# Queries of three head groups as float32r products, with the order of masks, outputs and loads changed

### Which function is being tuned?

```python
def attention(x, context, mask, Wq, Wkv, Wproj, bproj):      # 16 heads of 32
    q = (x @ Wq).reshape(B, N, H, d).transpose(0, 2, 1, 3)
    k, v = ...                                               # from context @ Wkv, 128 rows
    attn = jnp.einsum('bhnd,bhmd->bhnm', q, k) * scale
    attn = jnp.where(mask[:, None, :, :], neg, attn)
    attn = softmax1(attn)                                    # softmax with one extra zero logit
    return merge(jnp.einsum('bhnm,bhmd->bhnd', attn, v)) @ Wproj + bproj

def ffn(x, W, b, ids, weights):                              # 8 of 32 adapters, 512 x 512 each
    out = jnp.einsum('k,kod,bsd->bso', weights, W[ids], x)
    return out + jnp.einsum('k,ko->o', weights, b[ids])

x = x + tanh(g_xattn[0]) * attention(layernorm(x), ctx_1024, mask, ...)
x = x + tanh(g_ffn[0]) * ffn(layernorm(x), ...)
```

### Which lines change?

Queries of groups 1 to 3 are three float32r products (high by high, high weights by low tokens, low weights by high tokens) in place of one float32 product. ScalarE makes the high parts of the weights, VectorE those of the tokens and all low parts. The high and low buffers are shared with those of the adapter stage. The first masks take the place of five filler products. Values are computed from the first group on, group 0's numerators and sums ahead of the last scores, group 1's numerators and sums ahead of the last subtraction; the bias product goes to another bank. `third` is loaded ahead of `wv`, and `wproj` after adapter 4 instead of adapter 1. Adapter 4 is scaled by ScalarE and added by GpSimd instead of VectorE, and adapter 6 is scaled ahead of the copy of the bias.

```diff
-        O_BANK = (b6[:], b4[:], sc[:, 0, :], b6[:])
-        Z_BANK = (b7[:], b5[:], sc[:, 1, :], b7[:])
+        XT_BANK = (b6[:], b7[:], b6[:], b7[:])
+        K_BANK = (b5[:, 256:256 + M], b6[:, 0:M], b6[:, M:2 * M], b6[:, 2 * M:3 * M])
+        O_BANK = (b6[:], b4[:], b5[:], sc[:, 0, :])
+        Z_BANK = (b7[:], b7[:], sc[:, 1, :], b7[:])
...
+            sp.dma_start(third_sb[:], third).then_inc(third_in, 16)
             sp.dma_start(wv_sb[:], wv).then_inc(wv_in, 16)
-            sp.dma_start(third_sb[:], third).then_inc(third_in, 16)
             sp.dma_start(bias_p[:], bproj.partition_broadcast(P)).then_inc(bias_in, 16)
-            sp.wait_ge(w_in[1], 16)
+            sp.wait_ge(w_in[4], 16)
...
-            for n, k in enumerate((6, 7)):
+            for n, k in enumerate((4, 6, 7)):
                 pool.wait_ge(scaled, 3 + n)
...
+            def high_queries(a, groups, ready):
+                act.wait_ge(ready, 16)
+                part = slice((groups[0] - 1) * KB * P, groups[-1] * KB * P)
+                nc.scalar.copy(hi_1536[:, part], a).then_inc(wq_hi_ready, len(groups))
...
             keep_q0(0)
+            high_queries(second_sb[:, 3 * KB * P:4 * KB * P], (1,), second_in)
             keep_q0(1)
+            high_queries(third_sb[:], (2, 3), third_in)
             keep_q(1)
+            keep_k(1)
             exponentials(0, A)
-            keep_k(1)
             exponentials(0, B)
             keep_k(2)
             padding(0)
...
             keep_q(2)
             exponentials(1, A)
             exponentials(1, B)
+            padding(1)
+            act.wait_ge(v_mm, 1)
+            nc.scalar.activation(v_sb[:], b7[:], ACT.Copy, scale=tanh_g[:, 0:1]).then_inc(v_ready, 1)
+            scale_adapter(4)
+            keep_q(3)
             keep_k(3)
-            padding(1)
-            keep_q(3)
             exponentials(2, A)
             exponentials(2, B)
             padding(2)
             scale_adapter(5)
-            act.wait_ge(v_mm, 1)
-            nc.scalar.activation(v_sb[:], b7[:], ACT.Copy, scale=tanh_g[:, 0:1]).then_inc(v_ready, 1)
+            scale_adapter(6)
             act.wait_ge(bias_mm, 1)
-            nc.scalar.copy(bias_f[:], b6[:]).then_inc(bias_f_ready, 1)
+            nc.scalar.copy(bias_f[:], b4[:]).then_inc(bias_f_ready, 1)
             exponentials(3, A)
             exponentials(3, B)
             padding(3)
-            scale_adapter(6)
             scale_adapter(7)
 
...
+            def low_xt(i):
+
+                dve.wait_ge(xt_ready, 2 * i + 2)
+                nc.vector.tensor_copy(xt_hi[:, :, half(i)], xt[:, :, half(i)]).then_inc(xt_hi_ready, 1)
+                dve.wait_ge(xt_hi_ready, i + 1)
+                nc.vector.tensor_tensor(xt_lo[:, :, half(i)], xt[:, :, half(i)], xt_hi[:, :, half(i)].bitcast(F32),
+                                        ALU.subtract).then_inc(xt_lo_ready, 1)
+
+            def low_queries(a, groups):
+                dve.wait_ge(wq_hi_ready, groups[-1])
+                part = slice((groups[0] - 1) * KB * P, groups[-1] * KB * P)
+                nc.vector.tensor_tensor(lo_1536[:, part], a, hi_1536[:, part].bitcast(F32),
+                                        ALU.subtract).then_inc(wq_lo_ready, len(groups))
...
+            low_xt(0)
+            low_xt(1)
+            low_queries(second_sb[:, 3 * KB * P:4 * KB * P], (1,))
             dve.wait_ge(blank_ready, 2)
             dve.wait_ge(mix_ready, 1)
             quarter_maxima(0)
             maxima(0)
+            low_queries(third_sb[:], (2, 3))
...
-            add_adapter(4, 0)
+            invert_sums(0)
             quarter_maxima(3)
             maxima(3)
             divide(0)
-            add_adapter(4, 1)
+            invert_sums(1)
             divide(1)
+            invert_sums(2)
             divide(2)
+            invert_sums(3)
             divide(3)
-            add_x1(0)
             add_pool_sum(0)
             add_pool_sum(1)
+            add_x1(0)
             add_x1(1)
...
+            def queries(g, steps):
+
+                for step in steps:
+                    product, k = step // KB, step % KB
+                    if step == 0:
+                        pe.wait_ge(xt_hi_ready, 2)
+                        pe.wait_ge(wq_hi_ready, g)
+                        if g >= 2:
+                            pe.wait_ge(q_ready, g - 1)
+                    if step == KB:
+                        pe.wait_ge(xt_lo_ready, 2)
+                    if step == 2 * KB:
+                        pe.wait_ge(wq_lo_ready, g)
+                    last = mm(b4[:], (WQ_LO if product == 2 else WQ_HI)[g][:, k, :], (xt_lo if product == 1 else xt_hi)[:, k, :],
+                              start=(step == 0), stop=(step == 3 * KB - 1))
+                    if step == 3 * KB - 1:
+                        last.then_inc(q_mm, 1)
+
...
-            def outputs(g):
-                pe.wait_ge(exp_ready, 2 * g + 2 if g != 2 else 2 * GROUPS - 1)
+            def numerators(g):
                 if g == 0:
+                    pe.wait_ge(exp_ready, 2)
                     pe.wait_ge(v_ready, 1)
+                    pe.wait_ge(k_ready, GROUPS)
+                if g == 1:
+                    pe.wait_ge(exp_ready, 4)
                     pe.wait_ge(bias_f_ready, 1)
-                if g == 1:
-                    pe.wait_ge(q_ready, GROUPS - 1)
+                if g == 2:
+                    pe.wait_ge(exp_ready, 6)
                     pe.wait_ge(max_x_ready, GROUPS)
                 if g == 3:
-                    pe.wait_ge(o_ready, 1)
+                    pe.wait_ge(exp_ready, 8)
                 for j in range(HG):
                     at = D * (HG * g + j)
-                    mm(O_BANK[g][rows(j), :], v_sb[:, at:at + D], PROBS[g][:, j, :], start=True, stop=True,
-                       skip_group_check=True)
+                    last = mm(O_BANK[g][rows(j), :], v_sb[:, at:at + D], PROBS[g][:, j, :], start=True, stop=True,
+                              skip_group_check=True)
+                last.then_inc(num_mm, 1)
+
+            def sums(g, columns):
+                if g == 1:
+                    pe.wait_ge(exp_ready, 4)
+                    pe.wait_ge(z_x_ready, 1)
+                if g == 3:
+                    pe.wait_ge(z_x_ready, 2)
+                if g == 2:
+                    pe.wait_ge(exp_ready, 7)
                 for j in range(HG):
-                    last = mm(Z_BANK[g][rows(j), :], ones[:, 0:D].bitcast(F32), PROBS[g][:, j, :], start=True,
+                    last = mm(Z_BANK[g][rows(j), columns], ones[:, 0:D].bitcast(F32), PROBS[g][:, j, columns], start=True,
                               stop=True, skip_group_check=True)
-                last.then_inc(pv_mm, 1)
+                if columns.stop == TOK:
+                    last.then_inc(sum_mm, 1)
+
+            ALL = slice(0, TOK)
...
-            keep_busy(2)
+            pe.wait_ge(mask_ready, 1)
+            pe.wait_ge(eye_ready, 1)
+            masks((0, 1))
             transpose_x(1)
-            keep_busy(3)
+            masks((2, 3))
...
-            masks((0, 1))
             queries_0(1, range(KB))
-            masks((2, 3))
             scores(0)
 
-            pe.wait_ge(second_in, 16)
-            queries(1, (0, 1, 2))
+            queries(1, range(10))
             turn(0)
-            queries(1, (3,))
+            queries(1, (10, 11))
+            keys(1)
             pe.wait_ge(ones_ready, 1)
             subtract_maxima(0)
-            keys(1)
+            keys(2)
+            values(0, (0,))
             pe.wait_ge(exp_ready, 1)
             masks((0, 1))
-            keys(2)
+            values(0, (1,))
             pe.wait_ge(exp_ready, 2)
             masks((2, 3))
             scores(1)
 
-            queries(2, (0, 1, 2))
+            queries(2, range(11))
             turn(1)
-            queries(2, (3,))
+            queries(2, (11,))
+            values(1, (0, 1))
             subtract_maxima(1)
-            keys(3)
+            values(2, (0, 1))
+            values(3, (0,))
             pe.wait_ge(exp_ready, 3)
             masks((0, 1))
-            values((0,))
+            values(3, (1,))
             pe.wait_ge(exp_ready, 4)
             masks((2, 3))
             scores(2)
 
-            queries(3, (0, 1, 2))
+            queries(3, range(11))
             turn(2)
-            queries(3, (3,))
+            queries(3, (11,))
+            keys(3)
             subtract_maxima(2)
-            values((1,))
+            numerators(0)
+            sums(0, half(0))
             pe.wait_ge(exp_ready, 5)
             masks((0, 1))
-            values((2,))
+            sums(0, half(1))
             pe.wait_ge(exp_ready, 6)
             masks((2, 3))
             scores(3)
 
-            values((3,))
-            pe.wait_ge(k_ready, GROUPS)
+            pe.wait_ge(q_ready, GROUPS - 1)
             pe.wait_ge(b_in, 16)
             pe.wait_ge(mix_cols_ready, 1)
```

(98 more changed lines are left out.)

### Where does the old version spend its time?

The page is one execution under the profiler, slowest core; times in us unless marked ns, Lnnn a source line. Parts: engine busy times, 40 slices in busy tenths (PEclk is TensorE's granted clock), DMA queues, the critical chain, the costliest instruction groups (busy, mean ns, idle before and its releaser), DMA issues.

```text
span 88.2 us, 1017 instructions; the slowest of 8 cores (85.8 to 88.2 us)
## 1 busy us (share of the span) xinstructions
PE 81.8 (93%) x363; PEld 43.2 (49%) x363; DVE 56.7 (64%) x92; ACT 32.9 (37%) x45; POOL 41.5 (47%) x47
## 2 busy tenths in 40 slices
PE   3999799999899989998997999999999999999970
PEld 3777687734373444342332222324444437778860
DVE  2017671028503799979997359999759999974530
ACT  4101835110489057006567039930000683551200
POOL 2008380674089969220300000599976388698000
PEclk9999999999999999999999579999999999999999
DMA  0899999999999899999999100000000000005142
GB/s 9 208 266 270 318 297 327 295 276 362 307 320 327 260 349 279 331 327 357 249 319 405 52 0 4 0 0 0 0 0 0 0 0 0 0 0 196 42 155 90
DMA packets 3204, 15.43 MB, mean 175 GB/s; under 512 B 376, under 2 KB 760, under 8 KB 1792
## 3 DMA queue, kind: packets, MB, share of 16 engines
q0 software_dynamic: 1184, 8.41, 29.4%
q1 hardware_dynamic: 1872, 6.82, 25.0%
q10 hardware_dynamic: 144, 0.15, 0.7%
HBM read 14.32 MB, written 1.05 MB: 174 GB/s over the span
## 4 chain that ended last, share of the span: by engine, by line
DMA 43%; PE 42%; ACT 3%; POOL 3%; issue 3%; SPq 1%; DVE 0%; POOLq 0%
DMA adapter<-in_ffn_w,w_index 28%; DMA second_sb<-in_second 15%; PE sc L592 8%; PE b L592 8%; PE sc L704 7%; PE b L704 7%; PE b L578 4%; PE b L581 4%; POOL adapter L200 2%; ACT adapter L293 2%; PE b L498 1%; POOL b_rows L224 1%; PE sc L498 1%; PE sc L578 1%; PE sc L581 1%
## 5 line engine op out<-in xcount | busy, mean ns | idle before, releaser
L373 DVE TRANSPOSE_TENSOR_REDUCE quarter_max<-sc 128x64 f32<-128x2048 f32 x4 | 9.3, 2314 | 10.5 <-PE sc L551 10.4
L250 POOL TENSOR_TENSOR adapter<-adapter 128x1024 f32<-128x1024 f32 x2 | 4.7, 2369 | 13.6 <-ACT adapter L293 13.6
L408 DVE SCALAR_TENSOR_TENSOR adapter<-adapter,mix 128x1024 f32<-128x1024 f32 x8 | 10.8, 1395 | 0.0
L200 POOL DMA_INDIRECT adapter<-in_ffn_w,w_index x7 | 7.9, 1132 | 6.0 <-DMA second_sb<-in_second 2.7
L601 PE MATMUL b<-shift_row 128*128 128x512 f32 x25 | 9.2, 533 | 1.4 <-DVE shift_row L436 1.4
L365 DVE BATCH_NORM_STATS2 bn<-x_sb 128x6 f32<-128x512 f32 x8 | 5.5, 692 | 6.2 <-DMA x_sb<-in_x 6.0
L276 ACT ACTIVATE probs<-x_sb,shift,rstd 128x512 f32<-128x512 f32 x4 | 3.3, 818 | 13.2 <-POOL shift L208 13.2
L206 POOL TENSOR_TENSOR rstd<-var_eps,minus_half 128x1 f32<-128x1 f32 x8 | 5.6, 698 | 5.5 <-DVE var_eps L369 5.4
L601 PEld LDWEIGHTS b<-shift_row 128*128 128x128 f32 x25 | 6.5, 270 | 3.0 <-DVE shift_row L436 1.4
L526 PE MATMUL b<-xt,third_sb 128*128 128x512 f32 x16 | 7.6, 606 | 0.0
L592 PE MATMUL sc<-wp_sb,o_sb 128*128 128x512 f32 x16 | 7.6, 605 | 0.0
(11 more groups left out here) (104 smaller groups left out, 143.3 us busy)
## 6 DMA issues: line engine op xcount, KB each, us to landing
x_sb<-in_x SPq DMA_DIRECT2D x2, 512.0 KB, 7.0
second_sb<-in_second SPq DMA_DIRECT2D x1, 1024.0 KB, 12.9
wv_sb<-in_wv SPq DMA_DIRECT2D x1, 1024.0 KB, 16.9
wp_sb<-in_wproj SPq DMA_DIRECT2D x1, 1024.0 KB, 11.1
first_sb<-in_first SPq DMA_DIRECT2D x1, 768.0 KB, 9.8
out<-x_sb SPq DMA_DIRECT2D x3, 256.0 KB, 2.1
third_sb<-in_third SPq DMA_DIRECT2D x1, 512.0 KB, 17.7
bias_p<-in_bproj SPq DMA_DIRECT2D x1, 256.0 KB, 19.9
```

The lines of the kernel that those rows point to most:

```text
L200: nc.gpsimd.indirect_dma_start(out=adapter[k], out_offset=None, in_=ffn_w, in_offset=bass.IndirectOffsetOnAxis(ap=w_index[:, k:k + 1], axi ...
L250: nc.gpsimd.tensor_tensor(adapter[5][:, columns_of(i)], adapter[5][:, columns_of(i)], adapter[k][:, columns_of(i)], ALU.add).then_inc(pool ...
L373: nc.vector.tensor_reduce(quarter_max[:, :, 0:TB], sc[:].rearrange("p h (b i) -> p h b i", i=BLOCK), AX.X, ALU.max, apply_transpose=True). ...
L408: nc.vector.scalar_tensor_tensor(out=adapter[0][:, part], in0=adapter[k][:, part], scalar=mix[:, k:k + 1], in1=adapter[0][:, part], op0=AL ...
```

### How fast was the old version?

| what | value |
|---|---|
| median of 3 runs (range) | 91.02 us (89.89 to 91.16) |
| the profiled execution: its own time; span of its slowest core, 4 | 90.64 us; 88.2 us |
| spans of the 8 cores | 85.8 to 88.2 us |
| busy: PE, DVE, ACT, POOL | 93%, 64%, 37%, 47% |
| last loads in flight until | about 50 us, at about 320 GB/s |
| `wp_sb` (1 MB), issue to landing | 11.1 us |
| granted TensorE clock, core 4, 48 to 52 us; later stretches to 85 us | 0.57; 1.00 |
| core 7 (span 86.3 us): start of the last exponentials | 50.26 us, against 52.22 us on core 4 |
| scores of groups 0 to 3 begin, core 4 | 18.00, 26.76, 35.39, 44.02 us |

### What happened to the run time?

The kernel now needs 3.8% less time.

| | before | changed |
|---|---|---|
| median of 4 runs each (range) | 90.45 us (89.84 to 91.16) | 86.94 us (86.51 to 87.65) |
| ratio, 95% interval | | 0.9616 (0.9503 to 0.9730) |
| profiled execution: own time; span of its slowest core | 90.64; 88.2 us | 87.09; 85.3 us |
| busy PE, DVE, ACT, POOL | 93, 64, 37, 47% | 90, 71, 43, 52% |

What follows compares the result with a forecast made beforehand. It took a loop of latencies to bound the score cycles, and TensorE, never free, everything from 48 us on. Tail 1.9 plus subtraction 0.9 less bubbles 0.3 gave 2.5 us, so 88.5 us, range 86.7 to 90.6.

Steps and rivals of the forecast that it cites:

- The tail, 1.9 us less 0.3 us of bubbles: Behind the last subtraction: group 1's numerators and sums fall away, 1.00 and 0.86 us; bubbles in reordered outputs take back 0.3.
- The subtraction, 0.8 to 1.1 us sooner: Last subtraction, before at 51.70 us: starts at about 50.6 behind the bias copy, 1.1 sooner; near 0.8 where loads are quicker.
- The cycle stays near 8.7 us: While scores are made: each group's cycle waits for VectorE and ScalarE, so it stays near 8.7 us.
- float32r frees about 1 us a group that the loop does not want: Queries: 3.9 us a group as float32, 2.85 for float32r products; room filled with values, group 0's outputs and sums.
- Early masks bring nearly nothing: Start of the kernel: the first scores still wait for the copy of the queries, so early masks gain nearly nothing.
- The loads, about 3 us sooner: With the projection's 1 MB held back, adapter 4, before at 41.7 us, lands about 3 us sooner; adapter 6 at about 47.
- the other side: Adapter 4 lands near 42 us, scaling delays third exponentials 3 us, clock falls: 93.0 us; chance of over 2% slower 0.12.

### Why the prediction came true, and where its steps missed

**The main cause.** The kernel went from 90.45 to 86.94 us (ratio 0.9616) because products left the part where TensorE is never free, and went into waits for the maxima ahead of it. Behind the last subtraction TensorE had 33.84 us left before and 31.84 after, on a core at full clock. With group 1's numerators and sums alone put back there, the ratio was 1.005 (0.997 to 1.013), and nothing was left of the gain. At full clock the two products cost 1.4 us behind the subtraction (33.26 against 31.84 us, with both groups' outputs put back). With group 1's alone put back TensorE waits 1.60 and 1.15 us close together, and the granted clock fell on all eight cores, on four of them already behind the first wait. On the slowest core it read 0.50 from 49 to 55 us, and the stretch to the end took 36.14 us, 2.9 more than the products explain. In the changed kernel, where those waits are filled down to 0.60 and 0.16 us, the clock there stayed at 2.4 GHz on all eight cores of the first trace. So the filled wait pays twice.

**The tail, 1.9 us less 0.3 us of bubbles: the products right, the total of 2.00 us in part luck.** Group 1's numerators and sums took 1.74 us of TensorE before. The bubble came: the next sums now wait for the last group's exponentials, and the stretch up to the projection is 1.37 us shorter, not 1.74. The other 0.63 us was gained behind the projection's first product (29.84 to 29.21 us), which the prediction did not have. It stays when both groups' outputs are put back (29.25 us), so it isn't from the moved outputs. In the traces of core 7, ScalarE had the high part of the first tile for the adapter product ready at 70.37 us before, just ahead of that product at 70.47, and at 67.18 us after, with the projection still running. That this is the cause was not tested.

**The subtraction, 0.8 to 1.1 us sooner: right in size, wrong in reason on most cores.** Behind the fourth scores it came 0.81 us sooner at full clock. The prediction had the slowest core wait for the bias copy behind adapter 6, and the subtraction at 50.6 us. It did start at 50.74 us on the slowest core, but by luck: there the copy ended at 49.0 us, ahead of the turn's product at 49.26, the subtraction waited for VectorE's row, and the core was late by a clock fall at its start. The start from which the prediction counted, 51.7 us on core 4 before, was no plain one either: that core's clock fell to 0.50 ahead of it, so that it came 7.60 us behind the fourth scores, and 5.87 us on the seven others. The wait for the bias copy was real on three of eight cores in a repeat of the same kernel, 0.23 and 0.47 us on two of them. The third got adapter 6 at 48 us, TensorE stood for 4.24 us, the clock fell to 0.50, and that execution took 90.19 us. It is a hazard of the new order, not its usual cost.

**The cycle stays near 8.7 us: missed by 0.47 us over three, on the core at full clock.** They took 8.55, 8.37 and 8.64 us there. The first two lost the small waits of TensorE's order and a key copy between two exponentials; that these are the cause was read from the traces and not tested. The third varied from 8.62 to 9.42 us over the eight cores, 8.63 to 8.92 before: on core 2 VectorE's maxima started 2.1 us behind the third scores (35.68 and 33.61 us), behind additions of adapters, and 1.3 us behind them on core 7.

**float32r frees about 1 us a group that the loop does not want: the step that was weakest.** The freed time is nearer 0.7 us: from the start of the queries to the next product it is 3.65 us with float32 queries in the changed kernel and 2.95 us with float32r. And the loop is one of latencies only while TensorE has room. The change fills the room, and with float32 queries in it the cycles of core 7 grew by 1.6 us together and the kernel took 87.09 in place of 85.71 us. So float32r is worth 1.4 us together with the moves. What it is worth by itself, in the kernel before, was not measured.

**Early masks bring nearly nothing: missed by 0.30 us, and by a cost that the prediction put at nothing.** The prediction looked at the copy of the queries and not at the products ahead of it, which start sooner when two masks no longer stand in front (on a core of each trace the queries' second half started 6.62 in place of 6.95 us behind the first normalised tile). But on two of eight cores of the first trace, the slowest two, the clock fell in that stretch, and the first scores came 10.7 us behind the first normalised tile, where all eight cores took 9.4 us before. Whether the masks in place of filler products cause this is open.

**The loads, about 3 us sooner: right for adapter 4.** It landed at 35.7 to 37.9 us, against 38.3 to 41.7 before. Adapter 6 was forecast for 47 us, and in the first trace it held nothing up: its scaling began at 45.0 us on core 7, straight behind that of adapter 5. With the projection's weights behind adapter 1 again, adapter 4 landed at 39.2 to 41.5 us, ScalarE waited 5.15 us for it on one core ahead of the third exponentials, and the ratio was 0.9946 (0.9842 to 1.0049). That is the mechanism the prediction named for the other side, and holding back 1 MB is what avoids it.

The parts do not add up: putting back either the load or group 1's outputs loses nearly all of the gain, since each opens a wait on which an engine stalls, and behind which the clock fell on some or all cores.

### What carries over to other kernels?

Where a stage is a loop of latencies and the next keeps TensorE full, move products of the next into the waits of the first, and price both what leaves the full part and what the empty wait does to the clock. Judge a cheaper form of a product together with what fills the room it makes, as here it paid in full cycles. Before a load-dependent operation is put ahead of a copy on an in-order engine, check on every core when that load lands, and hold back loads that are needed later.

### What did the runs show of the hardware?

- With waits of 1.60 and 1.15 us and 0.33 us of work between, the granted clock of TensorE fell to 0.50 (1.2 in place of 2.4 GHz) on all eight cores, behind the second wait or, on four cores, already behind the first: the same eight records took 1.93 us in place of 1.06. With the wait of 1.60 us and then 1.7 us of work, it fell on four of eight. The same place with waits of 0.60 and 0.16 us kept 1.00 on all eight cores of the first trace of the changed kernel.
- Short waits are no safeguard: in the kernel before, core 4 had waits of only 0.40 and 0.15 us at this place, and its clock then read 0.50 from 49 to 51 us; the eight records took 1.84 us. The seven other cores, with the wait of 0.40 us or 0.39 us, kept the full clock. What sets that core apart is open.

```profile
47.67 0.33 PE L557 MATMUL b<-consts,quarter_max 128*128 128x128 f32 x1 [0.40 <-DVE quarter_max L373]
48.15 1.84 PE L578 MATMUL b<-probs,v_sb 128*32 128x512 f32 x8 [0.15 <-ACT bias_f L342]
```

- The clock also fell at the start on two of eight cores of the first trace of the changed kernel, behind waits of 2.60 and 2.35 us (0.57 from 11 to 15 us on both), and not on core 7 with a wait of 2.28 us. Those two took 10.7 us in place of 9.1 to the first scores. The wait alone does not decide it: one of 2.48 us was followed by a fall on a core of the run with the projection's weights early, and by none on a core of the run with float32 queries.
- Four products with 32 output columns each, on different column groups, took 0.86 us for all of them (the sums, eight records in the chain of waits of the changed kernel), where two float32 products of the projection with 128 columns took 1.72 us (four records): four packed products take the time of one. The Trainium skill ("TensorEngine Tiling (Array Packing)", When to Use Tiling) gives a fourfold column tiling where the left operand has 32 columns, and this trace agrees.
